# A mixed-precision FFN kernel with LoRA: two chunks' FFNs kept to the end, dummy products at the start, and a new order of weight pieces, of loads and of tail steps

## The edit

- The FFNs of chunks 0 and 1 are kept to the end (before, that of chunk 0 alone). Chunk 2 gets gate, up and down with no FFN steps between them; FFN steps begin in chunk 3.
- The ternary round of the weights has six staging slots instead of four, and runs through chunks 1 and 2, with rows of the tail buffers moved. The sums of absolute values take down's pieces first, with four loads ahead.
- PE makes 30 products of the ones at the very start. The first tile's products are ordered so that those with the high half of the weights come first. The first chunk of x is loaded ahead of the indices.
- In chunk 0, down's weight pieces are loaded after the second SiLU instead of before the first, and the spreads of the second part of b_gu stand ahead of the gather of a_d. DVE makes b_lo ahead of the rows of t_gu.
- down(i, 0) of the chunks without FFN waits for the pieces of act_lo one by one, as before; this now holds for chunk 2 too.
- In the tail, three of the six down products of the FFN run between the gated products (TAIL_DOWN). The last q is turned by DMA and not by PE. The tail's outputs and stores are spread accordingly.
- t_gu, its expanded form and t_d share memory with gact, and the expanded form has its lanes innermost, made by one broadcast copy for each half.

```diff
@@ -54,6 +55,8 @@
     FSTEPS = TILES * NBLK
     LAST = NCH - 1
 
+    KEPT = 2
+
     T_UNSCALE = 1.0 / 16.0
...
@@ -350,29 +374,46 @@
 
         STEPS = [("p", 0, 0), ("p", 1, 1), ("p", 2, 2), ("f", 0, 0), ("p", 3, 1), ("f", 1, 2), ("p", 4, 0),
                  ("f", 2, 1), ("p", 5, 2), ("f", 3, 0), ("f", 4, 1), ("f", 5, 3)]
-        THIRD_STEPS = [("p", 0, 0), ("p", 1, 1), ("p", 2, 2), ("p", 3, 0), ("p", 4, 1), ("f", 0, 2), ("f", 1, 0),
-                       ("f", 2, 1), ("p", 5, 2), ("f", 3, 0), ("f", 4, 1), ("f", 5, 3)]
-        SECOND_STEPS = [("p", n, (0, 1, 2, 0, 1, 3)[n]) for n in range(PAIRS)]
+        LONE_STEPS = [("p", n, (0, 1, 2, 0, 1, 3)[n]) for n in range(PAIRS)]
         FIRST_STEPS = [("p", n, (0, 1, 2, 3, 0, 1)[n]) for n in range(PAIRS)]
         assert PAIRS == 6 and FSTEPS == 6
 
 
 
-        TAIL = [(True, n) for n in range(FSTEPS)] + [(False, n) for n in range(FSTEPS)]
-        TAIL_ROWS = [(True, 0), (True, 1), (False, 0), (False, 1)]
+
+        TAIL = [(n, t) for n in (0, 1, None) for t in range(FSTEPS)]
+        TAIL_ROWS = [(n, row) for n in (0, 1, None) for row in range(TILES)]
+        TAIL_DOWN = {9: 0, 12: 1, 15: 2}
         TBANKS = 3
         CUT = 8 * P
-        FFNS = NCH - 2
+        FFNS = NCH - 1 - KEPT
...
         ABS_FIRST = 7
+        AHEAD = 4
         ABS_SECOND = [(7, 8, 9, 10), (11, 12, 13, 14), (15, 16, 17, 18, 19), (), (), ()]
-        ROUND_LATER = [THIRD[0:2], THIRD[2:6], THIRD[6:10]]
-        ROUND_THIRD = [THIRD[10:12], THIRD[12:14], THIRD[14:16], THIRD[16:20], (), ()]
+        ROUND_LATER = [THIRD[0:4], THIRD[4:6], THIRD[6:8]]
+        ROUND_THIRD = [THIRD[n:n + 2] for n in range(8, NP, 2)]
+        assert len(ROUND_THIRD) == PAIRS
...
@@ -278,20 +286,36 @@
             return min(F, (t + cnt) * P) - t * P
 
 
-        LEFT = [max(k for k in range(2 * NP) if k % SLOTS == j) - NP for j in range(HERE)]
-        assert LEFT[0] >= 0 and LEFT == list(range(LEFT[0], LEFT[0] + HERE))
+
+
+        SECOND = list(range(NGU, NP)) + list(range(NGU))
+        STAY = [10, 0, 1, 2, 3]
+        LEFT = [SECOND[max(k for k in range(2 * NP) if k % SLOTS == j) - NP] for j in STAY]
+        assert LEFT == SECOND[12:17] and max(LEFT) < NGU
         THIRD = LEFT + [n for n in range(NP) if n not in LEFT]
...
+            holds[j] = n, before + 1
...
             a_gu_in = x_stage[:, :, :].rearrange("p k n -> p (k n)")
 
+            load_x(0)
             sp.dma_start(idx[:, :], itok.rearrange("(a n) -> a n", a=1)).then_inc(s_idx, 16)
-            load_x(0)
             sp.wait_ge(s_idx, 16)
             expert = experts(0)
             gather_a_gu(expert, a_gu_first)
@@ -444,15 +485,15 @@
             gather_b(expert, s_braw, *B_RANGES[1])
             sp.wait_ge(s_zero, 1)
             sp.wait_ge(s_bhi, 1)
-            spread_b_gu((0, 2), b_hi, s_bgu_first, *B_RANGES[0])
+            spread_b_gu(HI_LANES, b_hi, s_bgu_first, *B_RANGES[0])
             sp.wait_ge(s_blo, 1)
-            spread_b_gu((1,), b_lo, s_bgu_first, *B_RANGES[0])
+            spread_b_gu(LO_LANES, b_lo, s_bgu_first, *B_RANGES[0])
+            sp.wait_ge(s_bhi, 2)
+            spread_b_gu(HI_LANES, b_hi, s_bgu, B_RANGES[0][1], B_GU)
+            sp.wait_ge(s_blo, 2)
+            spread_b_gu(LO_LANES, b_lo, s_bgu, B_RANGES[0][1], B_GU)
             gather_a_d(expert)
-            sp.wait_ge(s_bhi, 2)
-            spread_b_gu((0, 2), b_hi, s_bgu, B_RANGES[0][1], B_GU)
             spread_b_d((0, 2), b_hi)
-            sp.wait_ge(s_blo, 2)
-            spread_b_gu((1,), b_lo, s_bgu, B_RANGES[0][1], B_GU)
             spread_b_d((1,), b_lo)
             sp.wait_ge(s_xlo, 1)
             load_x(1)
...
                 store_y(LAST - 1, s)
-            sp.wait_ge(s_out, 16 * TILES * (LAST - 1))
...
+            sp.wait_ge(s_f, FBASE)
+            turn_q(qT)
+            sp.wait_ge(s_out, 16 * TILES * FFNS)
...
@@ -633,22 +682,38 @@
                 if kind == "p":
                     pe.wait_ge(s_act, PAIRS * i + n + 1)
...
+            def first_tile(bank):
+
+                w = [[gu_tile((wg, wu)[c][h], 0) for h in range(2)] for c in range(G2)]
+                to = [banks[bank][c][:, 0:CH] for c in range(G2)]
+                pe.wait_ge(s_xhi, 1)
+                for c in range(G2):
+                    pe.wait_ge(s_whi, piece_for("gu"[c], 0))
                     for k in range(KH):
-                        mm = pe.transpose(ps_xb[:, (s * KH + k) * P:(s * KH + k + 1) * P],
-                                          q[:, s, k * P:(k + 1) * P], idb[:, :])
-                mm.then_inc(s_tq, 1)
+                        pe.matmul(to[c], w[c][0][:, k, :], x_hi[:, k, :], start=(k == 0), stop=False)
+                pe.wait_ge(s_xlo, 1)
+                for c in range(G2):
+                    for k in range(KH):
+                        pe.matmul(to[c], w[c][0][:, k, :], x_lo[:, k, :], start=False, stop=False)
+                for c in range(G2):
+                    pe.wait_ge(s_free, piece_for("gu"[c], 0))
+                    for k in range(KH):
+                        pe.matmul(to[c], w[c][1][:, k, :], x_hi[:, k, :], start=False, stop=False)
+
+            def raise_clock():
+
+                pe.wait_ge(s_ones, 1)
+                some = ones.bitcast(F16)
+                for _ in range(30):
+                    pe.matmul(ps_o[1][:, 0:2 * P], some[:, 0:P], some, start=True, stop=True)
 
             def first_gate_up():
                 at = [bank for _, _, bank in FIRST_STEPS]
-                pe.wait_ge(s_xhi, 1)
-                pe.wait_ge(s_xlo, 1)
-                dense_pair(0, at[0], first=True)
+                first_tile(at[0])
+                for c in range(G2):
+                    dense_tile(1, c, at[0], False, first=True)
                 dense_pair(1, at[1], first=True)
                 lora_a(0)
                 dense_pair(2, at[2], first=True)
@@ -668,49 +733,54 @@
...
-                pe.wait_ge(s_tst, 2)
-                for _, n, bank in SECOND_STEPS:
+            def lone_gate_up(i):
+
+                pe.wait_ge(s_bgu, 16 * SLOT * (i + 1))
+                pe.wait_ge(s_tst, i + 1)
+                for _, n, bank in LONE_STEPS:
                     if n == 0:
                         lora_pair(n, bank)
                         continue
                     if n == 2:
-                        pe.wait_ge(s_yr, TILES)
+                        pe.wait_ge(s_yr, TILES * i)
                     if n in (3, 4):
-                        taken(1, "p", n - 3)
+                        taken(i, "p", n - 3)
                     gate_up_pair(n, bank)
+
+            def weight_totals():
                 taken(1, "p", 3)
                 pe.wait_ge(s_ones, 1)
...
@@ -757,15 +827,17 @@
                 pe.wait_ge(s_qhT[s], 16 * i)
                 down_rows(ps_u[s], qhT[:, s])
 
-            def body(i, first=False, second=False, third=False, last=False):
-                beside = not (first or second)
-                if first:
+            def body(i, fresh=False, last=False):
+                beside = not isinstance(i, int) or i > KEPT
+                if not beside and i == 0:
                     first_gate_up()
-                elif second:
-                    second_gate_up()
+                elif not beside:
+                    lone_gate_up(i)
+                    if i == 1:
+                        weight_totals()
                 else:
-                    gate_up(i, third)
-                down(i, 0, beside, first)
...
                 if beside:
...
@@ -798,51 +871,52 @@
                 kept, n = TAIL[t]
                 if t >= TBANKS:
                     pe.wait_ge(s_h, FBASE + t - TBANKS + 1)
-                ffn_block(n, t % TBANKS, qT_kept if kept else qT)
+                if kept is None and n == 0:
+                    pe.wait_ge(s_qT, 16 * TILES * NCH)
+                ffn_block(n, t % TBANKS, qT if kept is None else qT_kept[kept])
...
+                down_rows((ps_t, ps_x)[n % 2], tail_qhT_of(kept)[:, row])
 
             pe.wait_ge(s_y, RBASE - 1)
             tail_step(0)
             pe.wait_ge(s_y, RBASE)
             tail_step(1)
             pe.wait_ge(s_yr, TILES * NCH)
-            tail_step(2)
-            tail_step(3)
-            turn_last_q()
-            tail_step(4)
-            tail_step(5)
-            pe.wait_ge(s_qT_last, 1)
-            for t in range(6, 12):
+            for t in range(2, len(TAIL)):
                 tail_step(t)
-            tail_down(0)
-            tail_down(1)
+                if t in TAIL_DOWN:
+                    tail_down(TAIL_DOWN[t])
+            tail_down(3)
             tail_turn(banks[1])
-            tail_down(2)
-            tail_down(3)
+            tail_down(4)
...
@@ -943,71 +1013,85 @@
 
...
             def first_body():
                 for n, bank in enumerate(b for _, _, b in FIRST_STEPS):
                     silu(0, n, bank, fresh=True)
+                    if n == 1:
+                        for m in range(NGU, NGU + 4):
```

(158 more changed lines are left out.)

361 lines of the change are left out of this document (188 added, 173 removed).

## The program it belongs to

```python
def _L0_cond_ref(x, W_gate, W_up, W_down, A_gate, B_gate, A_up, B_up, A_down, B_down, lora_indices, layer_idx):
    def lora_add(base, inp, A, B):
        Ab = A[layer_idx][lora_indices]
        Bb = B[layer_idx][lora_indices]
        t = jnp.einsum('bri,bni->bnr', Ab, inp)
        return base + jnp.einsum('bor,bnr->bno', Bb, t) * SCALE
    gate = lora_add(jnp.einsum('bnh,fh->bnf', x, W_gate), x, A_gate, B_gate)
    up = lora_add(jnp.einsum('bnh,fh->bnf', x, W_up), x, A_up, B_up)
    act = jax.nn.silu(gate) * up
    return lora_add(jnp.einsum('bnf,hf->bnh', act, W_down), act, A_down, B_down)

def _L0_ffn_ref(x, w_gate, w_up, w_down):
    def activation_quant(x):
        scale = 127.0 / jnp.clip(jnp.max(jnp.abs(x), axis=-1, keepdims=True), EPS)
        return jnp.clip(jnp.round(x * scale), -128.0, 127.0) / scale
    def weight_quant(w):
        scale = 1.0 / jnp.clip(jnp.mean(jnp.abs(w)), EPS)
        return jnp.clip(jnp.round(w * scale), -1.0, 1.0) / scale
    def bitlinear(x, w):
        return jnp.einsum('bsi,oi->bso', activation_quant(x), weight_quant(w))
    g = bitlinear(x, w_gate)
    u = bitlinear(x, w_up)
    h = jnp.square(jax.nn.relu(g)) * u
    return bitlinear(h, w_down)

x = x + _L0_ffn_ref(_L0_cond_ref(x, ...), w_gate, w_up, w_down)
```

## Where the time went without the edit

| what | value |
|---|---|
| time, median of three | 1074.06 us |
| time of the profiled execution | 1074.31 us |
| span in its trace | 1072.5 us |
| PE (TensorE) busy | 1040.7 us, 97% |
| DVE busy | 600.8 us, 56% |
| ACT busy | 368.8 us, 34% |
| POOL busy | 133.0 us, 12% |
| HBM read | 87.16 MB |
| mean granted clock of TensorE | 0.994 |

### One profiled run, no edit

The page is one execution under the profiler, slowest core; times in us unless marked ns, Lnnn a source line. Parts: engine busy times, 40 slices in busy tenths (PEclk is TensorE's granted clock), DMA queues, the critical chain, the costliest instruction groups (busy, mean ns, idle before and its releaser), DMA issues.

```text
span 1072.5 us, 26614 instructions
## 1 busy us (share of the span) xinstructions
PE 1040.7 (97%) x10453; PEld 737.0 (69%) x10453; DVE 600.8 (56%) x1308; ACT 368.8 (34%) x487; POOL 133.0 (12%) x103
## 2 busy tenths in 40 slices
PE   6799989999999999999999999999999999999997
PEld 5668666776858667586776858668586776857643
DVE  5854757375473745638275473645628365373556
ACT  4556453151321514224151322504224151332334
POOL 1202020010111102011010111102011010111103
PEclk9899998999999999999999999999999999999999
DMA  9998974453446434454443445434454354443123
GB/s 306 330 370 207 271 196 127 118 157 91 108 125 156 128 84 129 118 152 125 115 152 88 115 125 152 132 84 114 129 157 125 102 151 96 121 125 92 35 54 80
DMA packets 138072, 151.34 MB, mean 141 GB/s; under 512 B 71569, under 2 KB 111122, under 8 KB 136114
## 3 DMA queue, kind: packets, MB, share of 16 engines
q1 hardware_dynamic: 123778, 123.19, 43.2%
q10 hardware_dynamic: 14256, 27.63, 7.7%
HBM read 87.16 MB, written 8.39 MB: 89 GB/s over the span
## 4 chain that ended last, share of the span: by engine, by line
issue 75%; POOL 9%; PE 9%; DMA 3%; DVE 2%; ACT 1%; SPq 1%; ACTq 0%; POOLq 0%; DVEq 0%
POOL act_area L1464 9%; PE ps_o L555 1%; PE ps_o L556 1%; PE ps_o L557 1%; DMA b_gu<-b_lo 1%; PE ps_u L752 1%; DMA w_area<-in_wgT 1%; DMA w_area<-in_wuT 1%; PE ps_g L734 0%; PE ps_g L626 0%; PE ps_u L628 0%; DVE wsum L1392 0%; SPq L416 0%; PE ps_u L556 0%; PE ps_g L556 0%
## 5 line engine op out<-in xcount | busy, mean ns | idle before, releaser
L1464 POOL TENSOR_TENSOR act_area<-gact,act_area 128x512 f16<-128x512 f32 x96 | 118.5, 1234 | 885.7 <-DVE act_area L1208 885.7
L1205 DVE SCALAR_TENSOR_TENSOR gact<-ps_u,gact 128x512 f32<-128x512 f32 x64 | 43.8, 685 | 193.3 <-ACT gact L921 193.3
L555 PE MATMUL ps_g<-x_hi,wg_hi 128*128 128x256 f16 (+1 forms) x508 | 139.5, 275 | 9.1 <-DVE wg_lo L1113 8.6
L556 PE MATMUL ps_g<-x_lo,wg_hi 128*128 128x256 f16 (+1 forms) x508 | 139.5, 275 | 0.0
L557 PE MATMUL ps_g<-x_hi,wg_lo 128*128 128x256 f16 (+1 forms) x508 | 139.4, 274 | 0.0
L555 PE MATMUL ps_u<-x_hi,wu_hi 128*128 128x256 f16 (+1 forms) x508 | 138.9, 274 | 0.0
L556 PE MATMUL ps_u<-x_lo,wu_hi 128*128 128x256 f16 (+1 forms) x508 | 138.8, 273 | 0.0
L557 PE MATMUL ps_u<-x_hi,wu_lo 128*128 128x256 f16 (+1 forms) x508 | 138.8, 273 | 0.0
L555 PE MATMUL ps_o<-wd_both,act_area 128*128 128x512 f16 (+1 forms) x352 | 133.6, 380 | 2.5 <-POOL act_area L1464 1.0
L557 PE MATMUL ps_o<-wd_both,act_area 128*128 128x512 f16 (+1 forms) x352 | 133.4, 379 | 0.0
L556 PE MATMUL ps_o<-wd_both,act_area 128*128 128x512 f16 (+1 forms) x352 | 133.3, 379 | 0.0
(11 more groups left out here) (203 smaller groups left out, 2133.6 us busy)
## 6 DMA issues: line engine op xcount, KB each, us to landing
b_raw<-in_b_all SPq DMA_DIRECT2D x120, 204.0 KB, 3.9
b_gu<-b_hi SPq DMA_DIRECT2D x30, 688.0 KB, 5.5
qhT_area<-in_a_d_all SPq DMA_DIRECT2D x128, 88.0 KB, 2.1
b_gu<-b_lo SPq DMA_DIRECT2D x15, 688.0 KB, 8.3
x_stage<-in_xc SPq DMA_DIRECT2D x16, 512.0 KB, 3.6
xres<-in_x SPq DMA_DIRECT2D x30, 256.0 KB, 2.8
out<-xres SPq DMA_DIRECT2D x30, 256.0 KB, 2.6
x_stage<-in_a_gu_all SPq DMA_DIRECT2D x112, 64.0 KB, 2.6
```

The source lines that it names most:

```text
L555: pe.matmul(psum_out, l_hi, r_hi, start=first, stop=False)
L556: pe.matmul(psum_out, l_hi, r_lo, start=False, stop=False)
L1205: v.scalar_tensor_tensor(out=a, in0=banks[bank][1][0:M, 0:n * CH], scalar=gate_unscale * ACT_SCALE, in1=a, op0=ALU.mult, op1=ALU.mult).the ...
L1464: nc.gpsimd.tensor_tensor(act_lo[0:M, 2 * p:2 * p + n].rearrange("p a n -> p (a n)"), gact[0:M, p % 2, 0:n].rearrange("p a n -> p (a n)"), ...
```

## Expected

PE sets the pace, busy 97% of the span in the loop; only its idle time and the slow clock after it could be gained. Terms 3 + 4 + 7.4 + 1.5 = 16 us gave 1058 us, range 1050 to 1068 us.

## Measured

Run time went up by 1.4%.

The changed kernel takes 1091.9 us (median of four runs, 1087.34 to 1092.65) against 1075.13 us for the kernel before beside it: a ratio of 1.0143, 95% interval 1.0097 to 1.0189. It is slower, by 16.8 us, where 1058 us was forecast.

The account below looks back on a forecast made before the run.

Parts of the forecast that it names:

- sum of 16 us: Whole kernel: gains of 3 + 4 + 7.4 + 1.5 us at start, first chunk, chunk 2 and tail, giving 1058 us.
- strongest way to the other side: Down's late weight loads and four loads ahead instead of up to eleven starve PE 10 us twice, slow clock behind; 1078 us.
- Start: First products: dummy products return 2.0 us of lower clock; earlier x load and high-half products give 1 us more.
- the wait for b_lo: First chunk: PE's 5.3 us wait and about 1.6 us of slow clock; 4 of the 7 us counted as gain.
- Rounding the weights: Chunk 2: spread rounding and six slots remove all 5.4 us of gact wait and slow clock, plus about 2 us.
- small stalls: Chunk 2's term: about 2 us of smaller stalls go along with the 5.4 us.
- Tail: 1033 to 1055 us: downs between blocks fill some of 3.1 us PE idle, fewer cover last scale chain; 1.5 us net.

## Review

### Why the prediction was wrong

**The main cause.** Chunk 1 took 78.7 us instead of 52.0 us. (Chunk 1 is counted from the first product of LoRA's A in down of chunk 0 to that of chunk 1; this product is a chunk's mark below.) ScalarE sums the absolute values of the FFN's weights there, and the change lets four of their loads be open where eleven were. With eleven allowed again, and nothing else changed, the kernel took 1074.68 us instead of 1091.9 us, a ratio of 1.0009 (0.9991 to 1.0026) to the kernel before. ScalarE's waits for loads at its 20 sums came to 31.7 us with four, 5.3 us with eleven again, and 1.2 us in the kernel before. With four, ScalarE issues a load only behind a sum, waits for it up to 8.47 us, and the SiLUs behind it in its order come late; PE then waits 5.7 us for a gated product and 10.5 us for the total of the sums, and runs at a granted clock of 0.88 between 110 and 120 us and 0.72 between 120 and 140 us. Of the 26.7 us of chunk 1, 20.1 us are PE standing still and 6.6 us its slower clock. A piece issued at 93.28 us was summed 18.8 us later.

**The step that failed.** The prediction gave the four loads ahead of the sums no term in its sum of 16 us, and no reason for that. It named them as its strongest way to the other side, "four loads ahead ... starve PE for 10 us twice", with 1078 us, and they cost 17.2 us in the median. In the kernel before, ScalarE's sums waited 1.2 us for loads with eleven open, and the 512 KB pieces of that round took medians of 11.0 to 15.1 us to land. That said how little was waited for at a depth of eleven, and nothing of a depth of four. The half of that warning on down's late weights did not come true: PE waited 2.2 us for them in all, and with these loads put back early the kernel still took 1089.93 us.

**The gain that did not come either.** Without the shallow depth the 16 us were not there: with eleven loads ahead the time was that of the kernel before. In that profile chunk 0 was 2.8 us shorter and chunks 2 and 3 were 5.5 us shorter beyond the FFN that left them, the tail gained nothing, and chunk 1 was still 6.8 us longer than before, 3.9 us of it PE standing still and 2.9 us a slower clock. The prediction had no term for that chunk. Which part of the change makes these 6.8 us was not tried.

**What else it takes.** Depth alone is not enough. The kernel before with four loads ahead took 1075.85 us, 1.2 us more than before. With down's weights also late it took 1079.31 us, and with down's pieces first as well 1078.54 us. From the other side, the changed kernel with its four loads ahead of b_hi (ScalarE's copy of LoRA's B for chunk 1) took 1089.78 us, with down's weights early 1089.93 us, with the indices first 1091.39 us. None of these parts is the partner by itself, and the differences among these three lie inside the spread of the changed kernel's runs (1087.34 to 1092.65 us). As long as SyncE's transposes of q stay in their place, the time goes with the number of the round's loads that are issued later than them (none or one: 1075 to 1076 us; three: 1079 us; five to eight: 1090 to 1092 us). But moving those transposes to the end of chunk 1's transfers, so that no load is behind them, took 1092.88 us: chunk 1 was 10.4 us shorter, chunk 2 was 7.1 us longer and the tail 2.9 us. ScalarE's sums still waited 22.8 us for loads in that run, and eight of the loads went out behind the gather of b_raw. So the transposes are part of what holds the loads up and not all of it; this wait of the sums, and not that count, is what all slow runs share (22.8 to 31.7 us, against 1.2 to 14.3 us in the others). Why the changed kernel comes to the transposes with eight loads unissued and the kernel before, at the same depth, with one, is open: each of its small delays was tried alone, not all together. The three runs that put parts into the kernel before leave out the new transfer order of SyncE and the work behind chunk 1.

The Trainium skill, page "DMA: Bandwidth & Descriptors", section "Queues, rings and completion order", says that each DMA engine goes round among the queue rows it has work for, packet by packet. By that rule a queue with few open loads still has to share with the other one; the trace of the changed kernel agrees as far as it shows both queues at work on the same engines between 90 and 112 us, ScalarE's 49.6% and SyncE's 44.0% of them.

**Start: right in kind, and mostly lost to one line of the same change.** It was to give 3 us from the clock and an earlier first product, and 4 us from the wait for b_lo. The timeline of PE after, answering to the earlier trace rows (start us, us):

```profile
1.04 5.31 PE L710 MATMUL ps_o<-xres 128*128 128x256 f16 x30 [1.04 <-DVE small L1182]
...
6.19 0.60 PE L695 MATMUL ps_g<-x_hi,wg_hi 128*128 128x256 f16 x4
...
9.07 0.28 PE L603 MATMUL ps_g<-x_hi,wg_hi 128*128 128x256 f16 x1
```

After 30 dummy products the first real one starts at 6.19 us instead of 8.64 us and runs at full pace (four in about 0.44 us, where the first 20 were 0.21 us apart before). The wait of 5.3 us for b_lo in chunk 0 is gone. But loading x ahead of the indices holds the gather of a_gu back from 5.04 to 7.90 us, and PE waits 4.4 us for it, and the granted clock is 0.50 between 22 and 25 us behind that wait: of the 7 us, 2.7 us came. With the indices first again, chunk 0 reached its mark at 53.67 us, 5.9 us earlier than the 59.57 us of before. So that one line took 3.2 us of this term; the time of the whole kernel, 1091.39 us, did not show it.

**Rounding the weights: right in kind.** The stall of 3.2 us and the slow clock after it were to give 5.4 us, with 2 us of small stalls. Chunks 2 and 3 took 19.7 us less; 14.0 us of this is the FFN that moved away, so 5.7 us are real, 2.6 us of PE standing still and 3.1 us of slow clock (the mean granted clock of the two chunks rose from 0.97 to 1.00). The stall of 3.2 us for gact is gone. A new wait of 2.2 us for act_lo, at 187 us, is the only one of PE left there, and about the size of what is missing from 7.4 us.

**Tail: mis-sized.** 1.5 us were counted; the tail grew by 14.0 us, just the FFN moved into it. PE stood still 9.7 us of it instead of 8.8 us. That downs between the gated blocks fill gaps is not shown by the window from 1033 to 1055 us (20.23 us busy instead of 18.91): with the indices first, the same tail began 3.0 us earlier and had 18.91 us there too. What is shown is a loss: only one down covers the last scale chain, where two did before, and PE's wait before it turns the last rows grew from 1.10 to 3.44 us. The rows, before and then after (timeline of PE):

```profile
1063.38 0.62 PE L808 MATMUL ps_g<-idb,stage 128*128 128x128 bf16 x8 [1.10 <-DVE stage L1418]
```

```profile
1082.05 0.61 PE L884 MATMUL ps_g<-b_raw,stage 128*128 128x128 bf16 x8 [3.44 <-DVE stage L1512]
```

### What to carry to other kernels

A depth of prefetch that hides next to nothing in one schedule (11 loads ahead or four: 1.2 us apart in the kernel before) can be worth 17 us in the next. Where an engine issues its next load behind its own work, read how long it waits for loads at that work, and count the loads still unissued when another queue's burst begins. Price the way in which a change can go wrong with the same rows as its gains, and if its price is as large as the sum, let the sum carry a share of it. Look at what a load moved to the front of a queue pushes back: 0.5 MB of x ahead of a few indices cost the gather behind them 2.9 us.

### What the hardware showed unexpectedly

- While the transposes of q were at work the DMA engines' share was high and their rate low: 1.38 and 125 GB/s between 96 and 100 us in the changed kernel. With the transposes moved to 142.5 us, the same 4 us had 1.00 and 258 GB/s. In the changed kernel the two transposes took 20.0 us to land, with eleven loads ahead 10.4 us, and in the kernel before 7.4 us.
- After the new wait of 3.44 us in the tail TensorE's clock fell in some executions and not in others. Seven profiled kernels have this tail and this wait (3.43 or 3.44 us): in three the clock stayed at 1.00, among them the changed kernel, and in four it fell. With the indices first the next stretch ran near 1.2 GHz, and the tail from its mark to the end took 70.8 us instead of 68.2 us. The windows from 1080 to 1085 us, of the changed kernel and of that run (PE busy, ..., clock, DMA share, GB/s):

```profile
1080.00:1085.00 5.00, 2.95 (x22) 1.72 (x23) 2.75 (x7) 2.13 (x4) 0.00 (x0) 1.00 0.15 55
```

```profile
1080.00:1085.00 5.00, 5.00 (x17) 1.97 (x16) 0.10 (x1) 1.45 (x3) 0.00 (x0) 0.55 0.14 52
```

- The first products of the kernel before were 0.21 us apart up to 12.65 us and 0.11 us apart from 12.83 us on, while the profile's column for the granted clock says 1.00 for all of that stretch: the slow start is seen in the spacing of the rows alone. The dummy products took it over: 17 of the 30 ran in the three microseconds from 2 to 5 us and twelve in the one from 5 to 6 us, and the real ones from 6.19 us on ran at 0.11 us each. The gain did not last: behind the wait of 4.4 us for a_gu the granted clock was 0.50 between 22 and 25 us.
